# A transformer block on eight cores: the next tile's front moved one position forward

### Which function is being tuned?

```python
h = layernorm(x)
q, k, v = heads(h @ Wq.T), heads(h @ Wk.T), heads(h @ Wv.T)
q = q / (norm(q) + 1e-6); k = k / (norm(k) + 1e-6)
q, k = rope(q), rope(k)
mask = (cols <= rows) & (cols > rows - 512)
y = softmax(where(mask, q @ k.T / 8, -inf)) @ v
x = x + layernorm(merge(y) @ Wproj.T)
x = x + layernorm(relu(layernorm(x) @ w1 + b1) @ w2 + b2)
```

### What was edited?

In slot i, the rows of tile i+2 are turned at position 9 (before, the rows of tile i+1 at position 0); keys and values of tile i+1 are at position 0, the queries at 1 and 2 (before, 1, 2 and 3). Squares, sums, norms, normalisation and rotation come one position forward, the second transposes are at 7 and 8. The turned rows get two buffers in place of one. The third transposes go from position 9 to 5 and from bank DK to DQ1 (in the last two tiles to the scores' bank), with new waits. A feed-forward piece goes from position 2 to 3. The third layer norm's statistics are at 9 in place of 8, and its reciprocal root on ScalarE at position 1 of the slot behind. On VectorE every mask comes first in its position.

```diff
--- before.py
+++ after.py
@@ -35,7 +35,7 @@
 
 
 POSITIONS = 10
-F_POS = (0, 1, 2, 4, 6, 7, 8, 9)
+F_POS = (0, 1, 3, 4, 6, 7, 8, 9)
 F_LAG = 6
 W2_SLOT = 10
 NF = NTILES * 8
@@ -154,7 +154,7 @@
         wp = sb("wp", [128, 8192], BF16, first)
         xa = [sb(f"xa{p}", [128, D], F32, first) for p in range(2)]
         ln1 = sb("ln1", [128, D], BF16, first)
-        lnT = sb("lnT", [128, D], BF16, first)
+        lnT = [sb(f"lnT{p}", [128, D], BF16, first) for p in range(2)]
         qT = [sb(f"qT{p}", [128, D], BF16, first) for p in range(2)]
         KT = sb("KT", [128, 6 * 256], BF16, first)
         VR = sb("VR", [128, 6 * 512], BF16, first)
@@ -180,7 +180,12 @@
         FB = ps("FB", [128, 512])
         t1_ps = DQ0[:, :].bitcast(BF16)
         t2_ps = DQ1[:, :].bitcast(BF16)
-        t3_ps = DK[:, :].bitcast(BF16)
+        t3_end = SS[:, 0:512].bitcast(BF16)
+
+        def t3_bank(j):
+
+            return t2_ps if j + 2 < NTILES else t3_end
+
 
         S = {s: ctx.enter_context(nc.semaphore(s)) for s in SEMS}
 
@@ -366,13 +371,10 @@
 
             def kv(j):
                 e.wait_ge(S["v_t1"], j + 1)
-
-                if j >= 4:
-                    e.wait_ge(S["v_t3"], j - 3)
                 if j >= 3:
                     e.wait_ge(S["v_pj"], 2 * (j - 2) - 1)
                 for c in range(8):
-                    ins = e.matmul(DK[:, :], lnT[:, c * 128:(c + 1) * 128], wkv[:, c * 512:(c + 1) * 512],
+                    ins = e.matmul(DK[:, :], lnT[j % 2][:, c * 128:(c + 1) * 128], wkv[:, c * 512:(c + 1) * 512],
                                    start=(c == 0), stop=(c == 7))
                 ins.then_inc(S["p_kv"], 1)
 
@@ -385,13 +387,16 @@
                 bank = (DQ0, DQ1)[half]
                 for c in range(8):
                     off = half * 4096 + c * 512
-                    ins = e.matmul(bank[:, :], lnT[:, c * 128:(c + 1) * 128], wq[:, off:off + 512],
+                    ins = e.matmul(bank[:, :], lnT[j % 2][:, c * 128:(c + 1) * 128], wq[:, off:off + 512],
                                    start=(c == 0), stop=(c == 7))
                 ins.then_inc(S["p_q"], 1)
 
             def t2(j, part):
                 if part == 0:
                     e.wait_ge(S["v_rope"], j + 1)
+
+                    if j >= 3:
+                        e.wait_ge(S["v_t3"], j - 2)
                     cols = (0, 1, 2, 3, 8, 9)
                 else:
                     e.wait_ge(S["v_t2"], 2 * j + 1)
@@ -449,10 +454,15 @@
 
             def t3_out(j):
                 e.wait_ge(S["g_ln3"], j + 1)
-
-                e.wait_ge(S["v_pj"], 2 * min(j + 2, NTILES))
-                if j >= 1:
+                if j + 2 < NTILES:
+
+                    e.wait_ge(S["v_qkn"], 3 * min(j + 4, NTILES))
+                    e.wait_ge(S["v_t2"], 2 * min(j + 3, NTILES))
+                else:
+
+                    e.wait_ge(S["a_exp"], STEP0[NTILES])
                     e.wait_ge(S["v_t3"], j)
+                t3_ps = t3_bank(j)
                 for c in range(8):
                     ins = e.transpose(t3_ps[:, c * 128:(c + 1) * 128], ln3[:, c * 128:(c + 1) * 128], ident[:])
                 ins.then_inc(S["p_t3"], 1)
@@ -477,17 +487,17 @@
                 j = i + 1
                 if j < NTILES:
                     if p == 0:
-                        t1(j)
-                    if p == 1:
                         kv(j)
-                    if p in (2, 3):
-                        q(j, p - 2)
+                    if p in (1, 2):
+                        q(j, p - 1)
                 if p == 5 and 1 <= i <= NTILES:
                     proj(i - 1, 0)
-                if p in (8, 9) and j < NTILES:
-                    t2(j, p - 8)
-                if p == 9 and 2 <= i <= NTILES + 1:
+                if p == 5 and 2 <= i <= NTILES + 1:
                     t3_out(i - 2)
+                if p in (7, 8) and j < NTILES:
+                    t2(j, p - 7)
+                if p == 9 and j + 1 < NTILES:
+                    t1(j + 1)
                 f = f_of(i, p)
                 if f is not None:
                     ffn1(f)
@@ -502,6 +512,7 @@
             q(0, 0)
             e.wait_ge(S["d_wq1"], 16)
             q(0, 1)
+            t1(1)
             e.wait_ge(S["v_const"], 1)
             t2(0, 0)
             t2(0, 1)
@@ -588,10 +599,12 @@
             def piece(i, p):
                 j = i + 1
                 if j < NTILES:
-                    if p in (1, 2, 3):
-                        squares(j, p - 1)
-                    if p == 4:
+                    if p in (0, 1, 2):
+                        squares(j, p)
+                    if p == 3:
                         norms(j)
+                if p == 1 and 2 <= i <= NTILES + 1:
+                    rstd_of(3, i - 2)
                 if p == 3 and i + 2 < NTILES:
                     rstd_of(1, i + 2)
                 if p == 7 and 1 <= i <= NTILES:
@@ -599,8 +612,6 @@
                 f = f_of(i, p)
                 if f is not None:
                     relu(f)
-                if p == 9 and 1 <= i <= NTILES:
-                    rstd_of(3, i - 1)
 
             e.wait_ge(S["v_const"], 1)
             rstd_of(1, 0)
@@ -645,7 +656,7 @@
 
             def t1_out(j):
                 e.wait_ge(S["p_t1"], j + 1)
-                e.tensor_copy(lnT[:, :], t1_ps[:, :]).then_inc(S["v_t1"], 1)
+                e.tensor_copy(lnT[j % 2][:, :], t1_ps[:, :]).then_inc(S["v_t1"], 1)
 
             def values(j):
 
@@ -743,31 +754,31 @@
             def t3_out(j):
                 e.wait_ge(S["p_t3"], j + 1)
                 dst = heads(ln3T[(j // 4) % 2][:], 8)[:, :, (j % 4) * 128:(j % 4) * 128 + 128]
-                e.tensor_copy(dst, heads(t3_ps[:, :], 8)).then_inc(S["v_t3"], 1)
+                e.tensor_copy(dst, heads(t3_bank(j)[:, :], 8)).then_inc(S["v_t3"], 1)
 
             def piece(i, p):
                 j = i + 1
                 if p == 0 and j < NTILES:
-                    t1_out(j)
-                if p == 1 and j < NTILES:
                     values(j)
-                if p in (1, 2, 3) and j < NTILES:
-                    sums(j, p - 1)
+                if p in (0, 1, 2) and j < NTILES:
+                    sums(j, p)
                 if p == 2 and i + 2 < NTILES:
                     ln1_stats(i + 2)
+                if p == 3 and j < NTILES:
+                    normalise(j)
                 if p == 4 and j < NTILES:
-                    normalise(j)
-                if p == 5 and j < NTILES:
                     rope(j)
                 if p in (5, 6) and 1 <= i <= NTILES:
                     pj_stats(i - 1, p - 5)
-                if p in (8, 9) and j < NTILES:
-                    t2_out(j, p - 8)
-                if p == 9 and 2 <= i <= NTILES + 1:
+                if p == 5 and 2 <= i <= NTILES + 1:
                     t3_out(i - 2)
+                if p in (7, 8) and j < NTILES:
+                    t2_out(j, p - 7)
                 if p == 7 and 1 <= i <= NTILES:
                     pj_out(i - 1)
-                if p == 8 and 1 <= i <= NTILES:
+                if p == 9 and j + 1 < NTILES:
+                    t1_out(j + 1)
+                if p == 9 and 1 <= i <= NTILES:
                     ln3_stats(i - 1)
 
             e.memset(VR[:], 1.0)
@@ -781,6 +792,7 @@
             normalise(0)
             e.wait_ge(S["d_cs"], 32)
             rope(0)
+            t1_out(1)
             e.wait_ge(S["d_m"], 32)
             t2_out(0, 0)
             t2_out(0, 1)
@@ -788,13 +800,11 @@
                 for p in range(POSITIONS):
                     s = step_at(i, p)
                     masked = s is not None and is_masked(i, s)
-                    if masked and p % 5 == 1:
+                    if masked:
                         mask(i, s)
                     if POSITIONS * i + p in ENDED_AT:
                         y_out(ENDED_AT[POSITIONS * i + p])
                     piece(i, p)
-                    if masked and p % 5 == 0:
-                        mask(i, s)
 
             e.wait_ge(S["d_b2"], 16)
             for j in range(NTILES):
```

### What did one profiled run look like?

The page is one execution under the profiler, slowest core; times in us unless marked ns, Lnnn a source line. Parts: engine busy times, 40 slices in busy tenths (PEclk is TensorE's granted clock), DMA queues, the critical chain, the costliest instruction groups (busy, mean ns, idle before and its releaser), DMA issues.

```text
span 1624.1 us, 23135 instructions; the slowest of 8 cores (1621.1 to 1624.1 us)
## 1 busy us (share of the span) xinstructions
PE 1488.0 (92%) x7328; PEld 640.9 (39%) x7328; DVE 816.6 (50%) x1522; ACT 682.5 (42%) x1145; POOL 128.8 (8%) x132
## 2 busy tenths in 40 slices
PE   2566789999999988999999999999999999999998
PEld 0222234444444433434444444434444444444443
DVE  2566666665666665556666666531033333333333
ACT  1334556666666644556666666663300000000000
POOL 2011011101011100100101010010000000000000
PEclk8678899999999999999999999999999999999999
DMA  9952111223534342221212211144055435533521
GB/s 179 177 126 74 44 53 66 101 82 92 124 111 130 91 112 84 93 90 66 78 66 94 89 68 63 66 182 156 14 194 182 147 112 181 182 119 141 181 78 40
DMA packets 35637, 175.69 MB, mean 108 GB/s; under 512 B 3984, under 2 KB 4000, under 8 KB 32064
## 3 DMA queue, kind: packets, MB, share of 16 engines
q1 hardware_dynamic: 31248, 113.78, 19.3%
q0 software_dynamic: 4272, 60.41, 15.3%
HBM read 133.81 MB, written 71.30 MB: 126 GB/s over the span
## 4 chain that ended last, share of the span: by engine, by line
PE 81%; DVE 5%; ACT 4%; ACTq 3%; issue 3%; DMA 2%; DVEq 1%; POOL 0%; POOLq 0%
PE FB L471 22%; PE SS L533 14%; PE YS L533 14%; PE DQ L388 7%; PE YS L432 5%; PE SS L411 4%; PE DK L375 4%; PE DK L446 4%; PE DQ L446 3%; PE DQ L471 3%; DMA sb_wq<-wq 2%; PE DQ L400 1%; ACTq L576 1%; ACTq L543 1%; ACT sb_E L568 1%
## 5 line engine op out<-in xcount | busy, mean ns | idle before, releaser
L471 PE MATMUL FB<-sb_ln3T,sb_w 128*128 128x512 bf16 x1856 | 442.5, 381 | 4.3 <-ACT sb_hst L586 2.9
L568 ACT ACTIVATE sb_E<-SS 128x1024 bf16<-128x1024 f32 x280 | 286.4, 1023 | 129.4 <-PE SS L411 119.0
L471 PEld LDWEIGHTS FB<-sb_ln3T,sb_w 128*128 128x128 bf16 x1856 | 173.0, 98 | 209.3 <-issue 28.3
L542 ACT ACTIVATE sb_st<-sb_st,sb_epsc 128x1 f32<-128x1 f32 x128 | 37.1, 290 | 474.2 <-DVE sb_st L812 426.7
L586 ACT ACTIVATE sb_hst<-FB,sb_b1f 128x512 bf16<-128x512 f32 x216 | 147.6, 683 | 159.2 <-PE FB L471 158.9
L432 PE MATMUL YS<-sb_E,sb_VR 128*128 128x512 bf16 x560 | 158.0, 382 | 18.5 <-DVE sb_E L705 12.4
L388 PE MATMUL DQ<-sb_wq,sb_lnT 128*128 128x512 bf16 x512 | 125.5, 389 | 7.9 <-DMA sb_wq<-wq 7.9
L717 DVE TENSOR_TENSOR sb_yT<-YS,sb_rs 64x512 bf16<-64x512 f32 x128 | 88.1, 689 | 71.7 <-ACT sb_rs L577 70.1
L411 PE MATMUL SS<-sb_qT,sb_KT 64*128 64x512 bf16 x560 | 112.2, 397 | 10.8 <-ACT sb_E L568 10.8
L807 DVE TENSOR_TENSOR sb_w<-SS,sb_w 128x512 f32<-128x512 f32 x32 | 22.1, 691 | 184.2 <-PE SS L533 184.2
L665 DVE TENSOR_REDUCE sb_st<-sb_sq 128x8 f32<-128x512 bf16 (+1 forms) x96 | 57.1, 596 | 111.3 <-ACT sb_sq L555 110.9
(11 more groups left out here) (80 smaller groups left out, 1474.6 us busy)
## 6 DMA issues: line engine op xcount, KB each, us to landing
hs<-sb_hst SPq DMA_DIRECT2D x56, 512.0 KB, 3.0
sb_xa<-x SPq DMA_DIRECT2D x32, 512.0 KB, 4.7
sb_xr<-x SPq DMA_DIRECT2D x32, 512.0 KB, 5.5
x1s<-sb_xr SPq DMA_DIRECT2D x32, 512.0 KB, 3.0
sb_w<-x1s SPq DMA_DIRECT2D x32, 512.0 KB, 4.8
sb_w<-hs POOLq DMA_DIRECT2D x4, 4096.0 KB, 16.9
y<-sb_w SPq DMA_DIRECT2D x32, 512.0 KB, 3.0
sb_hb<-hs POOLq DMA_DIRECT2D x3, 4096.0 KB, 16.9
```

Source lines behind the costliest of these rows:

```text
L471: ins = e.matmul(f_bank(f)[:, :], w1[:, off:off + 128], ln3T[sup % 2][:, c * 512:(c + 1) * 512], start=(c == 0), stop=(c == 7))
L568: e.activation(E[n % 4][:, :], SS[:, :], AF.Exp, scale=0.125).then_inc(S["a_exp"], 1)
```

### How fast was the old version?

| | us |
|---|---|
| median time | 1625.87 |
| profiled execution, its own time | 1625.7 |
| its span, slowest core (others 1621.1 to 1624.0) | 1624.1 |
| TensorE busy | 1488.0 (92%) |
| VectorE busy | 816.6 (50%) |
| ScalarE busy | 682.5 (42%) |
| TensorE busy from 60 to 250 us | 132.30 of 190 |
| TensorE busy from 250 to 1000 us | 722.71 of 750 |
| TensorE busy from 1160 to 1624 us | 455.39 of 464 |

### What was predicted before the run?

The prediction took TensorE to bound the kernel, its matrix work unchanged. About 17 us late and 15 us early, 32 us together, gave 1594 us, with a range of 1578 to 1611 us.

### Faster or slower?

Change in run time: -1.5%.

The changed kernel takes 1600.86 us (median of 4 runs, 1599.75 to 1601.96) against 1626.06 us for the kernel before beside it: ratio 0.9845, 95% interval 0.9833 to 0.9857, 25.2 us less. The span of the profiled core is 1598.2 us, 25.9 us less. Executions in which one die was disturbed are left out of every number here, so some kernels have fewer than four runs.

A forecast was written before the change was run, and what follows sets the result against it.

The forecast's parts named there:

- The early term: Before 300 us: turned rows copied before third statistics, 3 to 4 us less in about five slots; 15 us.
- the overlap with the waits: Before 300 us: saving overlaps waits of 15.0 (projection) and 14.0 us (second transposes), one loop through DQ0; 15 us, not 29.
- the late term: From 300 us: projection's wait at position 5 for the next tile's normalisation, 17.6 us, goes nearly whole; about 17 us won.
- The way by which the change could have been slower: In each of 32 slots TensorE waits about 1 us newly, for masks and third transposes; about 1635 us, chance 0.09.

### Why was the prediction right in its sum and wrong in its parts?

The main cause of the measured 25.2 us is the early part, where there is little or no feed-forward work to fill the slots (a slot is the pipeline's turn for one tile, timed here from the start of its projection): 22.6 us are won up to the projection of slot 6. Shown for 15.4 of them: on VectorE the copy of the turned rows now stands ahead of the third layer norm's statistics. With the statistics alone put back ahead of that copy, the kernel took 1617.43 us instead of 1600.86, 15.4 us were lost up to the projection of slot 6, and full slots stayed at 33.35 us. The prediction had named this: the changed order takes GpSimd's addition and the statistics out of the way from projection to turned rows, 3 to 4 us in each of about five slots. With the statistics put back, the copy stands behind 1.8 us of them, and in three of the five slots behind 1.1 us more in which they wait for GpSimd's addition. Where the trace of the changed kernel was read, in slot 2, that way became 2.2 us shorter, from 6.4 to 4.2; the five slots up to slot 6 became 18.9 us shorter, 3.8 each on average, but unevenly, from 1.2 to 8.3 us.

The early term was mis-sized: the prediction took 15 us for the early part, because of the overlap with the waits, and 22.6 were measured. A second piece of order was missing in it. The copy of the second transposes stands ahead of the projection's way out, which waits for ScalarE; with that way out alone put back ahead of the copy, the early part loses 9.6 us and every full slot 1.47 us (1644.24 us). With both put back the early part loses 16.5 us, so the two overlap. Of the 6 us left over, 3.5 lie before the projection of slot 1, which even then starts at 82.17 us where it was 85.63; positions, bank and clock were not parted there. The order is worth so much only together with the new positions: with the positions of the kernel before and a like order on VectorE, 6.4 us were won up to slot 6 and 19 lost afterwards, behind waits of its own. Part of the early gain is the clock: up to the projection of slot 6 TensorE's busy time fell from 142.5 to 138.1 us, counted from the first tile's keys and values on, and the granted clock from 60 to 250 us rose from 0.83 to 0.90 of 2.4 GHz. With the statistics put back the busy time is 143.4 us, so about 5 of the 15.4 us are the same matmuls at a lower granted clock (0.82 for 0.85 over that stretch).

The step that failed is the late term: the projection's wait for the normalisation, 17.6 us from 300 us on, "should go nearly whole", so 17 us were to be won. The wait went whole, and yet from slot 6 to slot 32 only 3.0 us were won: 10.6 us in the five slots at the start of the second sequence, and losses elsewhere, 0.36 us in most full slots, 33.35 us for 32.99. The change also moved a feed-forward piece from position 2 to position 3, where ScalarE takes the norms and a reciprocal root ahead of its relu, which empties the piece's bank (the move, unlike the order, was not put back by itself). The root waits 0.53 us for VectorE, the relu starts 0.74 us after its matmuls end, and the next feed-forward piece, which needs the same bank, waits 0.80 us. With that relu moved ahead of the norms, and nothing else, the kernel took 1582.48 us, full slots 32.73 us. So another queue took the gain back: the prediction followed VectorE and TensorE through the diff, not ScalarE.

That doesn't make the forecast 17 us right in its parts. With the relu moved, 20.4 us are won from slot 6 to slot 32 over the kernel before. Only 5.7 of them come from the eighteen full slots, where the projection's wait had been 9.4 us and the relu's is still 3.5. The five slots at the start of the second sequence give 15.5: there the projection's wait fell from 9.6 to 1.0 us, but the second transposes' wait of 4.6 us is gone too, and TensorE's busy time is 4.8 us less at a higher granted clock (0.99 for 0.96).

The Trainium skill says on its page "PSUM — Partial Sum Buffer", section "Engine vs sequencer instructions", that the queues of ScalarE, VectorE and GpSimdE are strictly first in, first out. The trace agrees: the relu's input was complete at 708.05 us, but it started only at 708.79, right behind the second half of the root ahead of it (708.68).

The Trainium skill's page "Perfetto Trace Analysis", section "Optimization Strategy", says that a gap that repeats on the engine that should be saturated can mean that there is too little memory for the next tile. Here such a gap, 0.80 us in every full slot, went to 0.18 us with the same single bank and one instruction of ScalarE moved ahead of four; whether a second bank would have done the same, no run here shows.

The way by which the change could have been slower, 1635 us, had two parts: masks that come first on VectorE and wait for the exponentials, and third transposes that share a bank with the second ones. The masks' new place did neither harm nor good: with them put back the kernel took 1600 us. The third transposes' new bank cost TensorE 5.0 us of waits before 300 us and none from there to 1000 us.

The kernel thus landed inside the range because an early term that was 7.6 us too small met a late term that was 14 us too large. The mechanism of the early term was right; that the sum came within 7 us is luck.

### What carries over to other kernels?

When a piece of work moves to another step of a software pipeline, read every engine's queue at the step where it arrives: what stands ahead of its eviction there, and what that waits for. In an in-order queue put the instruction whose input is ready and whose output the busiest engine needs ahead of one that must wait for a third engine; two such moves were worth 16.6 us (copy ahead of statistics) and about 18 us (relu ahead of norms and root) here. A removed wait is a gain only once the slot has been timed again from one mark to the same mark in the next.

### What was not expected of the hardware?

Over the longer stretches TensorE was granted more clock where it had less idle time, and the same matmuls were shorter; single slots don't all show it. In the kernel before, the eight matmuls of the projection's first half took 3.57 us in slot 1, at a granted clock of 0.50 of 2.4 GHz, and 1.89 us in slot 6, at 1.00. So a removed wait can come with more than its own length: in the five slots at the start of the second sequence TensorE's granted clock was 0.95 in four of five before and in two of five after, and its busy time there fell from 153.6 to 150.1 us, 3.5 of the 10.6 us won; the other 7.1 are waits, 18.6 us before and 11.5 after.
